# A fused attention and feed-forward kernel: the results of the first three groups are computed later, and stored in halves

## What was changed

- GpSimd takes the root for group 3 straight after that for group 2; the results of groups 0 and 1 both come after it, and wait until VectorE has ended the split of group 3.
- z has two buffers that alternate between groups.
- Of the four result products of group 2, TensorE issues three singly at n = 43, 44 and 49 (before: all four at n = 43); the fourth follows the last down step, and then come the four of group 3.
- The last group's attention output is turned at n = 6, 8 and 10 (before: 8, 10 and 11).
- Groups 1 and 2 are stored in halves of 384 KB, in an order that mixes the groups.

```diff
--- before.py
+++ after.py
@@ -101,7 +101,8 @@
 assert sum(PRODUCTS_AHEAD) + sum(PRODUCTS_AT) == (NG - 1) * TPC * TERMS
 
 
-DOWN_AFTER, Z_COPY_AFTER, Z_TURN_AFTER, LAST_TURN_AT = 6, 15, 19, (8, 10, 11)
+DOWN_AFTER, Z_COPY_AFTER, Z_TURN_AT, LAST_TURN_AT = 6, 15, (19, 31), (6, 8, 10)
+RESULT_AT = (43, 44, 49)
 
 
 
@@ -260,7 +261,7 @@
         cent = wide[:, 0:TPC * C].rearrange("p (t c) -> p t c", t=TPC)
         xc = [half_kb.bitcast(F16).rearrange("p (k a n) -> p k a n", k=KT, a=2)
               for half_kb in (wide[:, TPC * C:2 * TPC * C], fc_raw[:, :])]
-        zs = wide[:, 3072:3584]
+        zs = [wide[:, 3072:3584], wide[:, 3584:4096]]
         pool32 = sb("pool32", [P, 8192])
         p32 = pool32[:, 0:RING * UW].rearrange("p (r n) -> p r n", r=RING)
         p_hi = pool32[:, 4096:6144].bitcast(F16).rearrange("p (r n) -> p r n", r=RING)
@@ -475,17 +476,25 @@
                     sp.dma_start(dst, src).then_inc(w_loaded, 16)
 
 
-            for q in range(NG - 1):
-                if q < RESULTS_POOL:
-                    sp.wait_ge(out_pool, (q + 1) * TPC)
-                else:
-                    sp.wait_ge(out_dve, (q + 1 - RESULTS_POOL) * TPC)
-                sp.dma_start(out_v[:, q * TPC:(q + 1) * TPC, :], xtok[:, q, :, :]).then_inc(stored, 16)
-
+            def store(first, count):
+
+                sp.dma_start(out_v[:, first:first + count, :], xtok[:, first // TPC, first % TPC:first % TPC + count, :]
+                             ).then_inc(stored, 16)
+
+            sp.wait_ge(out_pool, TPC)
+            store(0, TPC)
+            sp.wait_ge(out_dve, TPC // 2)
+            store(2 * TPC, TPC // 2)
+            sp.wait_ge(out_pool, TPC + TPC // 2)
+            store(TPC, TPC // 2)
+            sp.wait_ge(out_pool, 2 * TPC)
+            store(TPC + TPC // 2, TPC // 2)
+            sp.wait_ge(out_dve, TPC)
+            store(2 * TPC + TPC // 2, TPC // 2)
             for t in range(TPC):
-                sp.wait_ge(out_dve, (NG - 1 - RESULTS_POOL) * TPC + t + 1)
-                sp.dma_start(out_v[:, (NG - 1) * TPC + t, :], xtok[:, NG - 1, t, :]).then_inc(stored, 16)
-            sp.wait_ge(stored, 16 * (NG - 1 + TPC))
+                sp.wait_ge(out_dve, TPC + t + 1)
+                store((NG - 1) * TPC + t, 1)
+            sp.wait_ge(stored, 16 * (5 + TPC))
 
         @block.tensor
         def _(pe):
@@ -745,28 +754,29 @@
             def turn_z(q):
 
                 pe.wait_ge(z_copied, q + 1)
-                if q >= RESULTS_POOL:
-                    if q == RESULTS_POOL:
-                        pe.wait_ge(p2_ready, 1)
-                    for t in range(TPC):
-                        n = NG * TPC + (q - RESULTS_POOL) * TPC + t
-                        if n - len(TILE_BANKS) < NG * TPC:
-                            pe.wait_ge(x1_ready, n + 1 - len(TILE_BANKS))
-                        else:
-                            pe.wait_ge(out_dve, n + 1 - len(TILE_BANKS) - NG * TPC)
-                        last = mm(ps[:, result_bank(q, t), 0:C], zs[:, t * P:(t + 1) * P], p2_parts[:, :], start=True, stop=True)
-                        last.then_inc(result_ready, 1)
-                    return
                 if q >= 1:
                     pe.wait_ge(zt_copied, q)
                 for t in range(TPC):
-                    last = mm(ps[:, TURN_BANK, Z_AT + t * DR:Z_AT + (t + 1) * DR], zs[:, t * P:(t + 1) * P], sum_parts[:, :],
-                              start=True, stop=True)
+                    last = mm(ps[:, TURN_BANK, Z_AT + t * DR:Z_AT + (t + 1) * DR], zs[q % 2][:, t * P:(t + 1) * P],
+                              sum_parts[:, :], start=True, stop=True)
                 last.then_inc(zt_ready, 1)
+
+            def result(n):
+
+                q, t = RESULTS_POOL + n // TPC, n % TPC
+                pe.wait_ge(z_copied, q + 1)
+                if n == 0:
+                    pe.wait_ge(p2_ready, 1)
+                if n < len(TILE_BANKS):
+                    pe.wait_ge(x1_ready, NG * TPC + n + 1 - len(TILE_BANKS))
+                else:
+                    pe.wait_ge(out_dve, n + 1 - len(TILE_BANKS))
+                mm(ps[:, result_bank(q, t), 0:C], zs[q % 2][:, t * P:(t + 1) * P], p2_parts[:, :], start=True, stop=True
+                   ).then_inc(result_ready, 1)
 
             def phase_c():
                 products = chain(*(project(q) for q in range(1, NG)))
-                for n in range(NG * JT + Z_TURN_AFTER - JT + 1):
+                for n in range(NG * JT + DOWN_AFTER + 9 - JT):
                     q, j = divmod(n, JT)
                     if j == 0 and q < NG:
                         turn_u(q)
@@ -779,11 +789,15 @@
                     if n < len(PRODUCTS_AT):
                         for _ in range(PRODUCTS_AT[n]):
                             next(products)
+                    if n in RESULT_AT:
+                        result(RESULT_AT.index(n))
                     done, step = divmod(n - DOWN_AFTER, 4)
                     if step == 0 and 0 <= done < NG * JT // 4:
                         down(*divmod(done, JT // 4))
-                    if n >= Z_TURN_AFTER and (n - Z_TURN_AFTER) % JT == 0:
-                        turn_z((n - Z_TURN_AFTER) // JT)
+                    if n in Z_TURN_AT:
+                        turn_z(Z_TURN_AT.index(n))
+                for n in range(len(RESULT_AT), (NG - RESULTS_POOL) * TPC):
+                    result(n)
 
             def first_maxima(c, first, count):
                 for t in range(first, first + count):
@@ -1008,11 +1022,9 @@
             def copy_z(q):
 
                 act.wait_ge(down_done, (q + 1) * (JT // 4))
-                if 1 <= q <= RESULTS_POOL:
-                    act.wait_ge(zt_ready, q)
-                if q > RESULTS_POOL:
-                    act.wait_ge(result_ready, (q - RESULTS_POOL) * TPC)
-                act.activation(zs[:, :], ps[:, Z_BANK, :], ACT.Copy).then_inc(z_copied, 1)
+                if q >= 2:
+                    act.wait_ge(zt_ready, q - 1)
+                act.activation(zs[q % 2], ps[:, Z_BANK, :], ACT.Copy).then_inc(z_copied, 1)
 
             def copy_turned(q, k, bank):
 
@@ -1638,8 +1650,9 @@
             rstd_c(0, 0)
             rstd_c(1, 1)
             rstd_c(2, 0)
+            rstd_c(3, 1)
+            g.wait_ge(u_split, NG * 4)
             results(0)
-            rstd_c(3, 1)
             results(1)
```

## The computation

```python
# x: (4, 384, 64, 64), one layer; N = 64*64 positions
x = x + conv_attention(_ln_c(x))          # attention on 96 of 384 channels, 1x1 projection, batch norms
t = _to_tokens(x)                         # (4, N, 384)
# _L0_ffn_ref, on layer-normalised tokens:
w_fc   = jnp.kron(c_fc_1, c_fc_2)         # (1536,32) x (1,12) -> (1536, 384)
w_proj = jnp.kron(c_proj_1, c_proj_2)     # (32,1536) x (12,1) -> (384, 1536)
h   = jax.nn.gelu(_ln_t(t) @ w_fc.T, approximate=False)
t   = t + h @ w_proj.T
x = _from_tokens(t, x)
```

## The kernel as it stood

| what | value |
|---|---|
| time, median of 3 runs | 273.89 us (273.58 to 274.1) |
| the profiled execution's own time | 273.73 us |
| its span, slowest core (all cores) | 271.9 us (268.9 to 271.9) |
| TensorE busy | 234.8 us, 86% |
| VectorE busy | 204.6 us, 75% |
| ScalarE busy | 189.8 us, 70% |
| GpSimd busy | 167.7 us, 62% |
| stores of whole groups | 3 of 768 KB, 3.6 us from issue to landing |
| stores of single tiles | 4 of 192 KB, 2.0 us from issue to landing |

### Profiler output for the unedited kernel

One profiled execution on the slowest core, in us unless ns is written; L12 is line 12 of the kernel. 1 busy time (PEld: TensorE's weight loads), 2 busy tenths in 40 slices (PEclk: granted clock), 3 DMA queues, 4 the chain that ended last, 5 costly groups with the idle time before them and its releaser, 6 DMA issues.

```text
span 271.9 us, 5919 instructions; the slowest of 8 cores (268.9 to 271.9 us)
## 1 busy us (share of the span) xinstructions
PE 234.8 (86%) x2238; PEld 162.8 (60%) x2238; DVE 204.6 (75%) x543; ACT 189.8 (70%) x298; POOL 167.7 (62%) x140
## 2 busy tenths in 40 slices
PE   0156879899979999999999999997999998996884
PEld 0155546687845677677776787785788544442132
DVE  0795898958898978878888787872558997999133
ACT  2039473567869788989899898969964666757550
POOL 0047558656059879997989879896785010575600
PEclk9999999999999999999999999999999999999799
DMA  3999999000000000430003300024006000012243
GB/s 55 280 277 284 287 183 169 12 0 2 0 0 2 2 0 5 67 54 0 2 2 56 62 2 0 4 44 76 2 2 114 6 0 0 4 41 75 76 147 127
DMA packets 13820, 17.13 MB, mean 63 GB/s; under 512 B 3456, under 2 KB 12928, under 8 KB 13792
## 3 DMA queue, kind: packets, MB, share of 16 engines
q1 hardware_dynamic: 11392, 13.54, 20.0%
q0 software_dynamic: 2112, 3.15, 7.2%
q10 hardware_dynamic: 288, 0.07, 0.1%
HBM read 10.46 MB, written 3.15 MB: 50 GB/s over the span
## 4 chain that ended last, share of the span: by engine, by line
PE 66%; issue 8%; POOL 8%; DVE 7%; ACT 7%; DMA 2%; ACTq 0%; POOLq 0%; DVEq 0%
PE ps L600 9%; PE ps L547 7%; PE ps L707 7%; PE ps L633 5%; PE ps L635 5%; PE ps L637 5%; PE ps L630 5%; PE ps L584 5%; PE ps L732 3%; PE ps L741 3%; DMA ident<-in_ident 2%; PE ps L556 2%; PE ps L757 2%; PE ps L521 2%; ACT vq L893 2%
## 5 line engine op out<-in xcount | busy, mean ns | idle before, releaser
L1598 POOL TENSOR_TENSOR pool<-pool 128x1024 f16<-128x1024 f32 x46 | 99.8, 2196 | 17.4 <-ACT pool L968 17.2
L1257 DVE TENSOR_REDUCE mxp<-ps 128x1 f32<-128x512 f32 x96 | 64.4, 689 | 11.6 <-PE ps L547 9.9
L968 ACT ACTIVATE pool<-ps 128x1024 f32<-128x1024 f32 x56 | 56.9, 1032 | 1.3 <-PE ps L600 1.3
L964 ACT ACTIVATE pool<-ps 128x1024 f16<-128x1024 f32 x46 | 47.4, 1030 | 13.0 <-PE ps L600 12.9
L633 PE MATMUL ps<-vs,pool 128*128 128x97 f16 x368 | 52.8, 206 | 0.4 <-DVEq L1186 0.4
L635 PE MATMUL ps<-vs,pool 128*128 128x96 f16 x368 | 52.7, 207 | 0.0
L637 PE MATMUL ps<-vs,pool 128*128 128x97 f16 x368 | 52.6, 205 | 0.0
L1006 ACT ACTIVATE pool<-ps,gelu_scale 128x512 f32<-128x512 f32 x48 | 31.0, 691 | 19.7 <-PE ps L732 19.6
L635 PEld LDWEIGHTS ps<-vs,pool 128*128 128x128 f16 x368 | 35.8, 97 | 6.8
L633 PEld LDWEIGHTS ps<-vs,pool 128*128 128x128 f16 x368 | 35.5, 97 | 5.8 <-issue 0.9
L547 PE MATMUL ps<-ks,qs 96*128 96x512 bf16 x96 | 36.5, 382 | 0.5 <-DVE mxp L1257 0.4
(11 more groups left out here) (179 smaller groups left out, 462.6 us busy)
## 6 DMA issues: line engine op xcount, KB each, us to landing
xtok<-in_xtok SPq DMA_DIRECT2D x7, 768.0 KB, 14.2
xtok<-shift_row POOLq DMA_DIRECT2D x4, 768.0 KB, 6.7
out<-xtok SPq DMA_DIRECT2D x3, 768.0 KB, 3.6
wide<-in_x SPq DMA_DIRECT2D x8, 192.0 KB, 13.0
xtok<-in_xtok SPq DMA_DIRECT2D x4, 192.0 KB, 6.9
out<-xtok SPq DMA_DIRECT2D x4, 192.0 KB, 2.0
wp_raw<-in_w_proj_t SPq DMA_DIRECT2D x1, 576.0 KB, 8.2
fc_raw<-in_fc_t SPq DMA_DIRECT2D x3, 192.0 KB, 10.2
```

The lines of the kernel that those rows point to most:

```text
L964: act.activation(p_hi[:, i % RING, :].rearrange("p (h n) -> p h n", h=KPU), scores, ACT.Exp, scale=SCALE).then_inc(high_act, 1)
L968: act.activation(p32[:, i % RING, :].rearrange("p (h n) -> p h n", h=KPU), scores, ACT.Exp, scale=SCALE).then_inc(exp_done, 1)
L1257: v.tensor_reduce(mxp[:, t, c:c + 1], ps[:, MAX_BANKS[n % 2], :], AX.X, ALU.max).then_inc(mx_free, 1)
L1598: g.tensor_tensor(p_lo[:, i % RING, :], p32[:, i % RING, :], p_hi[:, i % RING, :], ALU.subtract).then_inc(low_pool, 1)
```

## On the chip

Change in run time: -1.1%.

The changed kernel took 270.80 us, median of four runs (270.22 to 271.03), against 273.87 us for the kernel before (also four runs). The ratio is 0.9885, with an interval of 0.9869 to 0.9901: 3.1 us faster. The prediction had 268.9 us, in a range of 267.0 to 271.2.

The account below looks back on a forecast made before the run. The end was taken to be set by a chain from engine to engine, with VectorE's split of group 3 standing out. Gains of 3.1 + 0.85 + 1.5 = 5.5 us, less 0.5 for stores, net 5.0, gave 268.9 us, range 267.0 to 271.2.

Parts of the forecast that it names:

- the split was stretched by GpSimd: VectorE's split of group 3 takes 3.4 us beside GpSimd's results for group 1, about 2.5 us more than group 1's 0.9.
- TensorE's 3.12 us of idle time: Before TensorE's turn of group 3: the wait goes, as it can turn straight after group 2's up products; 3.1 us gained.
- the earlier turns of the last group's input: Before TensorE's turn of group 1: turning the last group's input earlier saves 0.85 us.
- The single result products: Group 2's four result products delay the next up product 2.75 us; issued singly they mostly fall into waits, gaining 1.5 us.
- I take 0.5 us off: Final stores: halves of groups 1 and 2 leave close to the last four tiles, 1.5 MB in some 4 us; 0.5 us lost.
- The way to a slower kernel: Split no shorter without GpSimd, which ends at 267 us and holds queued halves: 274.7 us; slower by over 0.2%, chance 0.04.

## Looking back

### Why the prediction was right, and where a term was off

**What caused the outcome.** The kernel is 3.1 us faster (ratio 0.9885) because GpSimd's element-wise work no longer runs beside VectorE's split of group 3, the four operations that part the group's normalised tokens into float16 halves and on which TensorE waits. That was isolated: the kernel before with nothing but one wait added, which holds GpSimd's results of group 1 until that split has ended, took 270.12 us against 274.11 us (ratio 0.985, interval 0.9825 to 0.9875). One wait is worth at least as much as the whole change. With that wait and all the rest of the change, but the results of group 0 left early, the kernel took 267.92 us (ratio 0.9774), so the rest is worth about 2 us more; holding back the results of group 0 as well lost about 3 us again.

**That the split was stretched by GpSimd: right.** The prediction read this from two splits of the same trace, 0.9 us with GpSimd idle and 3.4 us with GpSimd at work. With GpSimd held back the split of group 3 took 0.9 us, in the changed kernel and in the kernel before with one wait; with the wait taken out of the changed kernel it took 3.4 us again. Operation by operation, 0.22 to 0.29 us became 0.75 to 0.94 us. Operations that read PSUM took the same time beside GpSimd as without it: the copy after the turn 0.42 us, an addition to the residual 0.60 us. The Trainium skill, page "SBUF — State Buffer", section "Who interferes with whom", states that VectorE and GpSimd hold one pair of ports in turns, whole instruction by whole instruction, and that VectorE needs it when it has two inputs in SBUF or copies or casts within SBUF in its two-port modes; the trace agrees, since both the split's two-input operations and its casts slowed down (0.28 to 0.94 us, 0.23 to 0.75 us); that it is the ports was not tested apart from this.

**That TensorE's 3.12 us of idle time would go: right.** TensorE's turn of group 3 gained 4.3 us in all, 1.0 of it from the earlier turns of the last group's input (forecast 0.85) and 3.3 from the splits (forecast 3.1). Runs bear the 3.3 out: the wait for the split of group 3 alone gained 2.5, and with the results of group 0 put back beside the split of group 2 the turn came 0.8 later.

**Not in the sum: TensorE's clock, 0.9 us.** After those 3.12 us of idle time the granted clock of the kernel before fell to 0.77 and 0.79 on average over some 8 us, a mix of 2.4 and 1.2 GHz. In the changed kernel it stays at 1.00, and from the turn of group 3 to the first result product 0.9 us more is gained. With the one wait alone the same 0.9 us showed on the slowest core, and up to 2.0 us on the others. The Trainium skill, page "TensorE: Matmul & The Clock Gate", Part 1, says that the clock has two levels, 2.4 and 1.2 GHz, and drops to the lower one after idleness. The traces agree: in slices of 1 us the lower level shows as 0.50, after idle times of 2.34 and 3.12 us and not after one of 0.60.

**The single result products: right.** Three of the four result products of group 2 in TensorE's waits instead of four in a row gained 1.3 us (forecast 1.5). The fourth now lies with those of group 3, under ScalarE's copy of z, and cost nothing: the last down step and VectorE's last result both moved by 6.5 us. The 1.3 and the 1.0 above are read from traces; no run tried either part alone. Two runs that differ by both, the z buffers and the halved stores, the kernel before with the one wait and the changed kernel with the results of group 0 put back, have VectorE's last result 2.3 us apart, which is their sum.

**The step that failed: "I take 0.5 us off" for the stores.** It was 3.1 us. The prediction saw that GpSimd would end at 263 us (it ended at 263.08), that the second halves of groups 1 and 2 go out beside the last four tiles, and that this is 1.5 MB in about 4 us. But it did not add these 4 us to the 263 us; it subtracted a guess from the gain. When GpSimd ended, two halves of 384 KB and four tiles of 192 KB were still to go, 1.57 MB, and VectorE's last result was only 0.8 us away. At the trace's 370 GB/s these take 4.2 us and began to move at about 264 us, so they could not be out before 268.3. The last store landed 5.4 us after the last result; it had been 2.3 us before. The numbers at hand would have told: a tile of 192 KB takes 2.0 us from issue to landing, of which moving it at 370 GB/s is 0.5, so 1.5 us are fixed, and 263 + 1.5 + 4.2 us puts the end of the span near 268.8 (an estimate; it was 269.2).

That the stores set the end of the changed kernel was tested from both sides. With the results of group 0 put back ahead of the root for group 3, so that GpSimd ends 6.5 us sooner, the kernel took 267.92 us (ratio 0.9774), although VectorE ended 0.8 us later. With the slow split put back in, VectorE ended 4.6 us later, and the span only 1.8 us. The rival, that ready stores merely stand in line behind GpSimd's, is the smaller part: with the order of the stores changed, the DMA engines ran without a gap through the last 2.0 MB, the span ended 0.8 us sooner by the median of the cores, and the last store still landed 4.5 to 4.9 us after the last result (269.48 us).

**The way to a slower kernel** (the split no shorter without GpSimd) did not occur. The prediction's 268.9 us missed by 1.9 us: 6.5 us gained where 5.5 were forecast, 3.1 us lost where 0.5 were. As the stores set the end, the larger gain of the chain did not reach the time; that 270.80 us is still within the forecast range rests on its width, up to 271.2, and not on a term that foresaw it.

### What to carry to other kernels

When a trace shows the same VectorE operation at two lengths, look at what GpSimd does beside the longer one, and hold only the part of GpSimd's work that collides with the step others wait for: here one wait was worth 4 us, and moving the results of a second group late as well cost 3. Work moved to the end brings its stores along: lay the bytes still to be stored along the clock from the moment they are ready, at the rate that the trace shows, and compare that end with the end of the chain; the later one counts, not the sum of both gains. An idle time of TensorE on the chain costs more than its length if the granted clock falls after it, here 0.9 to 2.0 us more.

### What the runs showed of the hardware that was not expected

- A shorter idle time was followed by the longer drop of the clock. With the wait taken out of the changed kernel TensorE idled 2.34 us before the turn of group 3, and the granted clock was 0.50 in every slice of 1 us from 250 to 256 us (the down step took 1.94 us, against 1.06); in the kernel before it idled 3.12 us, and the clock was 0.50 only from 255 to 257 us, with 0.64 and 0.65 in the slices beside. Even on the eight cores of the kernel before, whose turn of group 3 came equally late, the clock cost between 0.9 and 2.0 us. The length of the idle time alone doesn't tell what it costs.
- GpSimd paid little in the collision: four of its products took 3.30 us beside a split and 3.25 us alone, and four of its additions 4.20 us beside VectorE's work that follows the split and 3.87 us alone, while the operations of VectorE's split took three to four times as long.
- With several stores queued in the changed kernel, their issue slowed down too: from 0.37 us to as much as 0.97 us on SyncE.
